# Routed results kept in slot order and gathered with addition on the way back

### What does this kernel compute?

```python
def _moe_forward(x, gate_w, w_gate_up, w_down, ws_gate_up, ws_down):
    # HIDDEN = 256, FFN = 176, N_EXPERTS = 64, TOP_K = 6, SHARED_FFN = 352
    logits = jnp.einsum('th,eh->te', x.astype(jnp.float32), gate_w.astype(jnp.float32))
    scores = jax.nn.softmax(logits, axis=-1)
    topk_w, topk_ids = jax.lax.top_k(scores, TOP_K)
    topk_w = topk_w / (jnp.sum(topk_w, axis=-1, keepdims=True) + EPS)
    comb = jnp.zeros((T, N_EXPERTS), dtype=x.dtype)
    comb = comb.at[jnp.arange(T)[:, None], topk_ids].add(topk_w.astype(x.dtype))
    gu = jnp.einsum('th,efh->tef', x, w_gate_up)
    g, u = (gu[..., :FFN], gu[..., FFN:])
    act = jax.nn.silu(g) * u
    act = act * comb[:, :, None]
    routed = jnp.einsum('tef,ehf->th', act, w_down)
    sgu = jnp.einsum('th,fh->tf', x, ws_gate_up)
    sg, su = (sgu[..., :SHARED_FFN], sgu[..., SHARED_FFN:])
    shared = jnp.einsum('tf,hf->th', jax.nn.silu(sg) * su, ws_down)
    return routed + shared
```

### What does the change do?

Results are stored tile by tile, in slot order, into `y_sorted` (159 x 128 rows), by plain DMAs from ScalarE. It is filled with zeros under the dense layer. The way back is by gathers: for each rank, from the last to the first, and each chunk, GpSimd waits until the last tile that this rank and chunk needs has been stored (`limit`, worked out in `route`), and gathers the rows with addition straight into `x_sb`, 128 rows at a time, 96 gathers in all. `add_parts` is gone: its shared experts run on TensorE ahead of the tile loop, and SyncE stores each chunk once its gathers have landed. Row gathers run up to 80 tiles ahead, into own buffers, `rows` and the work space lent by the shared experts. `route` accumulates the six ranks in one PSUM tile and needs no folding. The loops of ScalarE and VectorE are unrolled.

```diff
-FLIGHT = 12
+FLIGHT = 80
+GROUP = 8
+RESULTS = 8
+LANDING = 5
@@ mlp
+            sp.wait_ge(zero_set, 1)
+            sp.dma_start(sorted_dram.rearrange("(n p) d -> p n d", p=P),
+                         zero[:, :].unsqueeze(1).to_broadcast([P, NTILE, D])).then_inc(zero_stored, 16)
+            sp.wait_ge(zero_stored, 16)
@@ route, tensor
-                    ins = pe.matmul(ps_place(k), at_cell[:, k, i, :], at_tile[:, k, i, :],
-                                    start=i == 0, stop=i == NTT - 1)
-                ins.then_inc(turned_back, 1)
+                    ins = pe.matmul(ps_place, at_cell[:, k, i, :], at_tile[:, k, i, :],
+                                    start=k == 0 and i == 0, stop=k == TOP - 1 and i == NTT - 1)
@@ route, vector
+            dve.tensor_copy(plan.slots[:, :, 0:TOP], slot_i[:, :, 0:TOP])
+            dve.tensor_reduce(latest[:, :, :], tile_f[:, :, 0:TOP].rearrange("p (c i) k -> p c k i", i=CT), AX_X, ALU.max)\
+                .then_inc(latest_known, 1)
+            dve.tensor_reduce(last[:, :], ps_latest, AX_X, ALU.max).then_inc(last_known, 1)
-            for k in range(TOP):
-                fold(k)
...
+            dve.tensor_scalar(plan.limit[:, :], ps_last, 1.0, None, ALU.add)
+            dve.wait_ge(turned_back, 1)
+            dve.tensor_scalar(plan.source[:, :], ps_place, -1.0, 0.0, ALU.add, ALU.max)
@@ experts, tensor, ahead of the loop
+            for c in range(EARLY, NCH):
+                shared_gate_up(c, 0)
+                if c > EARLY:
+                    shared_down(c - 1)
+                for m in range(1, nm):
+                    shared_gate_up(c, m)
+            for n in range(2):
+                look_up(n)
+            pe.wait_ge(pads_set, 1)
+            shared_down(NCH - 1)
@@ experts, scalar
+            def store(n):
+                if not exists(n):
+                    return
+                act.wait_ge(y_copied, n + 1)
+                act.dma_start(sorted_dram[n * P:(n + 1) * P, :], y[n % LY][:, :]).then_inc(y_stored[n % LY], 16)
+
+            def place(n):
...
+                act.wait_ge(y_stored[n % LY], 16 * (n // LY + 1))
+                act.sem_inc(placed, 1)
+
+            for n in range(N_LATE):
+                shared_gate(n)
+            for n in range(-2, NTILE + 2 + LANDING):
+                copy_x(n + 2)
+                gate(n + 1)
+                store(n - 2)
+                place(n - 2 - LANDING)
@@ experts, gpsimd
             def fetch(n):
                 z = n % L
+                if n == n_own + NTT:
+                    pool.wait_ge(shared_made, NCH - EARLY)
                 if n >= L:
                     pool.wait_ge(x_turned, n - L + 1)
+                    pool.wait_ge(share_taken, n - L + 1)
+                pool.indirect_dma_start(out=x[z], out_offset=None, in_=rows_dram[:, :],
+                                        in_offset=bass.IndirectOffsetOnAxis(ap=plan.source[:, n:n + 1], axis=0))\
+                    .then_inc(x_loaded[z // GROUP], 16)
+
+            def gather(i, k, before):
+                if i % CT == 0:
+                    wait(pool, gathered[i // CT], 16 * CT * before)
+                pool.indirect_dma_start(out=x_sb[:, i, :], out_offset=None, in_=sorted_dram[:, :],
+                                        in_offset=bass.IndirectOffsetOnAxis(ap=plan.slots[:, i, k:k + 1], axis=0),
+                                        compute_op=ALU.add).then_inc(gathered[i // CT], 16)
+
+            for n in range(NTILE):
                 fetch(n)
+            pool.wait_ge(late_added, NCH - EARLY)
+            pool.wait_ge(early_added, EARLY)
+            for before, k in enumerate(reversed(range(TOP))):
+                for c in range(NCH):
+                    limit = plan.limit[0:1, c * TOP + k:c * TOP + k + 1]
+                    pool.wait_ge(placed, pool.value_load(limit, min_val=1, max_val=NTILE))
+                    pool.sem_inc(rank_placed, 1)
+                    pool.wait_ge(rank_placed, before * NCH + c + 1)
+                    for i in range(c * CT, (c + 1) * CT):
+                        gather(i, k, before)
@@ experts, sync, after the weights
+            for c in range(NCH):
+                sp.wait_ge(gathered[c], 16 * CT * TOP)
+                sp.dma_start(y_dram[c].rearrange("(i p) d -> p i d", p=P), x_sb[:, c * CT:(c + 1) * CT, :])\
+                    .then_inc(out_stored, 16)
+            sp.wait_ge(out_stored, 16 * NCH)
```

More of the change, by code:

```diff
@@ L1027, with mlp @@
 NORM_AT = NM - 6
-def mlp(nc, tag, x_sb, ident, xn, decoder, n_decoded, n_scaled):
+def mlp(nc, tag, x_sb, ident, xn, decoder, n_decoded, n_scaled, sorted_dram):
     turn_at = {NORM_AT + 1: 0, NORM_AT + 2: 1}
@@ L1039, in mlp @@
         gs = s.sbuf("gs", [P, 2, CHUNK])
+        zero = s.sbuf("zero", [P, D])
+        zero_set = s.sem("zero_set")
+        zero_stored = s.sem("zero_stored")
         inner = s.sbuf("inner", [P, RING, CHUNK])
@@ L1266, in __init__, with route @@
         self.end = s.sbuf("end", [P, NE], I32)
-def route(nc, tag, x_sb, rows, ident, ident_bf, gate_w, ws_gate_up, ws_down, rows_dram, plan, source, target, shared):
+        self.source = s.sbuf("source", [P, NTILE], U32)
+        self.slots = s.sbuf("slots", [P, NTT, 8], U32)
+        self.limit = s.sbuf("limit", [1, NCH * TOP], I32)
+def route(nc, tag, x_sb, rows, ident, ident_bf, gate_w, ws_gate_up, ws_down, rows_dram, plan, shared):
     xn_all = rows[:, :, 0:D]
@@ L1317, in route @@
         at_cell = s.sbuf("at_cell", [P, TOP, NTT, P], F16)
[L1318 to L1321, removed]
+        latest = s.sbuf("latest", [P, NCH, TOP])
+        last = s.sbuf("last", [NCH * TOP, 1])
         ps_a = s.psum("ps_a", [P, 2, S])
@@ L1362, in route @@
         turned_back = s.sem("turned_back")
+        latest_known = s.sem("latest_known")
+        last_known = s.sem("last_known")
+        last_turned = s.sem("last_turned")
         block = ctx.enter_context(nc.Block())
@@ L1367, in on_pool @@
             return k % 2 == 0
-        def ps_place(k):
-            return ps_a[:, k // 3, (k % 3) * NTILE:(k % 3 + 1) * NTILE]
+        ps_place = ps_a[:, 0, 0:NTILE]
+        ps_latest = ps_a[0:NCH * TOP, 1, D:D + P]
+        ps_last = ps_a[0:1, 1, D + P:D + P + NCH * TOP]
         @block.sync
@@ L1546, in turn_back, with turn_latest, turn_last @@
                 for i in range(NTT):
-                    ins = pe.matmul(ps_place(k), at_cell[:, k, i, :], at_tile[:, k, i, :],
-                                    start=i == 0, stop=i == NTT - 1)
-                ins.then_inc(turned_back, 1)
+                    ins = pe.matmul(ps_place, at_cell[:, k, i, :], at_tile[:, k, i, :],
+                                    start=k == 0 and i == 0, stop=k == TOP - 1 and i == NTT - 1)
+                if k == TOP - 1:
+                    ins.then_inc(turned_back, 1)
+            def turn_latest():
+                pe.wait_ge(latest_known, 1)
+                pe.transpose(ps_latest, latest[:, :, :].rearrange("p c k -> p (c k)"), ident[:, :])
+            def turn_last():
+                pe.wait_ge(last_known, 1)
+                pe.transpose(ps_last, last[:, :], ident[0:NCH * TOP, 0:NCH * TOP]).then_inc(last_turned, 1)
             turn(0)
@@ L1568, in _ @@
             gate_up(1, 2)
+            turn_latest()
             turn_owner()
@@ L1572, in _ @@
                 turn_back(k)
+                if k == TOP - 2:
+                    turn_last()
         @block.vector
@@ L1590, in mark_cells @@
                 ins.then_inc(cells_set, 1)
[L1592 to L1604, removed]
             dve.wait_ge(logits_done, NCH)
@@ L1675, in _, with experts @@
             mark_cells(3)
+            dve.tensor_reduce(last[:, :], ps_latest, AX_X, ALU.max).then_inc(last_known, 1)
             mark_cells(4)
             mark_cells(5)
-            for k in range(TOP):
-                fold(k)
[L1681 to L1689, removed]
+            dve.wait_ge(last_turned, 1)
+            dve.tensor_scalar(plan.limit[:, :], ps_last, 1.0, None, ALU.add)
+            dve.wait_ge(turned_back, 1)
+            dve.tensor_scalar(plan.source[:, :], ps_place, -1.0, 0.0, ALU.add, ALU.max)
+def experts(nc, tag, ident, w1, w2, rows_dram, sorted_dram, y_dram, plan, x_sb, rows, shared):
     R = PLACES
@@ L1693, in experts @@
     L = FLIGHT
+    LY = RESULTS
+    FS, sizes = shared.width, shared.sizes
+    nm = len(sizes)
     with ExitStack() as ctx:
         s = Scope(nc, ctx, tag)
-        x = [s.sbuf(f"x{z}", [P, ROW]) for z in range(L)]
+        work = s.sbuf("work", [P, 2 * (1 + nm) * CHUNK])
+        shared_gs = work[:, 0:2 * CHUNK].rearrange("p (z t) -> p z t", z=2)
+        shared_inner = work[:, 2 * CHUNK:].rearrange("p (z m t) -> p z m t", z=2, m=nm)
+        n_lent = work.shape[1] // ROW
+        n_own = L - NTT - n_lent
+        x = [s.sbuf(f"x{z}", [P, ROW])[:, :] for z in range(n_own)]
+        x += [rows[:, i, :] for i in range(NTT)]
+        x += [work[:, i * ROW:(i + 1) * ROW] for i in range(n_lent)]
```

(225 more changed lines are left out.)

138 lines of the change are left out of this document (13 added, 125 removed).

### What did one profiled run look like?

One profiled execution on the slowest core, in us unless ns is written; L12 is line 12 of the kernel. 1 busy time (PEld: TensorE's weight loads), 2 busy tenths in 40 slices (PEclk: granted clock), 3 DMA queues, 4 the chain that ended last, 5 costly groups with the idle time before them and its releaser, 6 DMA issues. The chain is left out here.

```text
span 1393.8 us, 21357 instructions
## 1 busy us (share of the span) xinstructions
PE 1253.9 (90%) x6241; PEld 882.5 (63%) x6241; DVE 772.9 (55%) x2026; ACT 451.0 (32%) x889; POOL 494.9 (36%) x594
## 2 busy tenths in 40 slices
PE   5879998988999999969799979669999999999975
PEld 3545555657888888846455546447777777777743
DVE  6658777846634343356445536735555555555556
ACT  2215554456523232222234422712222222222210
POOL 7003332343200000020300001857777777777720
PEclk9959999999999999989899989879999999999988
DMA  8798665601000000027543202076677666743248
GB/s 277 222 211 120 98 94 80 95 10 47 15 0 1 1 1 1 1 68 246 178 116 104 57 25 85 1 237 209 205 208 217 201 194 202 209 130 83 51 155 267
DMA packets 107295, 164.51 MB, mean 118 GB/s; under 512 B 24295, under 2 KB 56923, under 8 KB 107200
## 3 DMA queue, kind: packets, MB, share of 16 engines
q1 hardware_dynamic: 89824, 122.49, 33.5%
q0 software_dynamic: 15264, 38.69, 9.7%
q10 hardware_dynamic: 2112, 2.10, 0.4%
HBM read 122.43 MB, written 48.69 MB: 123 GB/s over the span
## 5 line engine op out<-in xcount | busy, mean ns | idle before, releaser
L1809 PE MATMUL experts_ps_gu<-experts_wgu,experts_xt 128*128 x636 | 227.3, 480 | 2.2 <-ACT experts_xt L1855 2.2
L941 DVE TENSOR_REDUCE att_mx<-att_ps 128x1 f32<-128x512 f32 (+3 forms) x240 | 151.8, 652 | 91.9 <-PE att_ps L739 53.3
L739 PE MATMUL att_ps<-stacks_ks,stacks_qs 96*128 96x512 f32 (+4 forms) x384 | 156.8, 476 | 31.0 <-PEq L165 16.4
L1938 POOL DMA_INDIRECT y_parts<-experts_y,moe_target x159 | 163.2, 1026 | 56.9 <-issue 35.7
L1932 POOL DMA_INDIRECT experts_x<-x_rows,moe_source x159 | 155.4, 978 | 58.3 <-issue 46.4
L1855 ACT ACTIVATE experts_xt<-experts_ps_x 128x256 f32<-128x256 f32 x159 | 61.1, 384 | 333.1 <-PE experts_ps_x L1798 327.2
L875 ACT ACTIVATE att_pt<-att_ps 128x1024 f32<-128x1024 f32 (+3 forms) x160 | 121.8, 764 | 135.1 <-PE att_ps L761 134.4
L1829 PE MATMUL experts_ps_y<-experts_wd,experts_ht 96*128 x636 | 163.7, 379 | 0.9 <-DVE experts_ht L1886 0.9
L1809 PEld LDWEIGHTS experts_ps_gu<-experts_wgu,experts_xt 128*128 128x128 f32 x636 | 108.7, 191 | 68.9 <-issue 35.7
L1886 DVE COPY experts_ht<-experts_ps_h 96x256 f32<-96x256 f32 x159 | 66.9, 421 | 120.8 <-PE experts_ps_h L1819 119.9
L739 PEld LDWEIGHTS att_ps<-stacks_ks,stacks_qs 96*128 96x128 f32 (+1 forms) x384 | 80.2, 214 | 83.0 <-issue 43.7
(11 more groups left out here) (224 smaller groups left out, 2234.2 us busy)
## 6 DMA issues: line engine op xcount, KB each, us to landing
experts_wgu<-L_ffn_w_gate_up SPq DMA_DIRECT2D x64, 352.0 KB, 3.5
stacks_qs<-q_parts SPq DMA_DIRECT2D x112, 128.0 KB, 3.4
stacks_ks<-k_parts SPq DMA_DIRECT2D x112, 128.0 KB, 4.2
experts_wd<-L_ffn_w_down SPq DMA_DIRECT2D x64, 192.0 KB, 4.3
combine_got<-y_parts SPq DMA_DIRECT2D x24, 512.0 KB, 8.9
v<-stacks_values SPq DMA_DIRECT2D x4, 1024.0 KB, 6.7
stacks_vs<-v SPq DMA_DIRECT2D x16, 256.0 KB
dense_words<-codes SPq DMA_DIRECT2D x3, 1024.0 KB, 10.0
```

Of the source, the lines that this page charges most:

```text
L739: ins = pe.matmul(out, qs[a][z][0:rows_a, h, i * P:(i + 1) * P], ks[a][z][0:rows_a, h, 0:width(i)], start=a == 0, stop=a == last_part and ...
L941: dve.tensor_reduce(mx[:, hs[0]:hs[-1] + 1, i], ps_1[:, (u.n * ng + g) % 2, 0:len(hs) * width(i)] .rearrange("p (h w) -> p h w", h=len(hs) ...
L1809: ins = pe.matmul(ps_gu[:, u.bank, 0:2 * FE], xt[:, u.bank, k, :], at_place(wgu, u, k), start=k == 0, stop=k == KD - 1)
L1938: pool.indirect_dma_start(out=parts_dram[:, :], out_offset=bass.IndirectOffsetOnAxis(ap=target[:, n:n + 1], axis=0), in_=y[n % L][:, :], i ...
```

### How long did it take before?

| | us |
|---|---|
| median of 3 runs | 1392.05 (1390.01 to 1392.78) |
| profiled execution, its own time | 1395.51 |
| its span in the profile | 1393.8 |
| TensorE busy | 1253.9 (90%) |
| VectorE busy | 772.9 (55%) |
| GpSimd busy | 494.9 (36%) |

### What happened to the run time?

The kernel now needs 1.2% more time.

The changed kernel takes 1409.39 us (median of 4 runs, 1407.7 to 1411.44) against 1392.41 us of the kernel before beside it. The ratio is 1.0121, 95% interval 1.0094 to 1.0147: the change makes the kernel slower by 1.2%. The profiled span is 1408.5 us against 1393.8 us.

What follows compares the result with a forecast made beforehand. TensorE was taken to pace the expert loop: late shared chunks end near 942, 9 us filling puts the fourth gate at about 951, last matmul about 1355, copy and store near 1359, gathers hidden. Predicted 1358 us, range 1348 to 1382.

Steps and rivals of the forecast that it cites:

- The loop and its start: Expert loop on TensorE: fourth gate moves from 930.1 to about 951, last matmul from 1334.2 to about 1355.
- the price of the shared experts in the old tail: Late shared chunks ahead of the loop: two more gate and up pairs and two downs, about 34 us from near 908.
- the folding saved in the routing: Before the late shared chunks: folding of ranks, about 4 us of VectorE, is gone, so they start near 908.
- a faster filling: From the first turn of rows to the fourth gate: 9 us instead of 12.2, rows and weights having long landed.
- The old tail of 59.6 us: Everything behind the loop, from 1334.2 to 1393.8, is removed; one copy and one store close it near 1359.
- the price of a gather: Adding gathers on GpSimd priced like a scatter, 1.28 us each (0.98 and 0.30 of issue); 48 take 61 us.
- The counter-case in the prediction: Adding gathers slower than scatters: at 2.5 us each the end comes at about 1411 us; slower side's chance 0.08.
- How many gathers are left late: Behind the empty tiles: three last ranks, 48 gathers, start near 1283, end near 1345; output out by 1353.
- Zeros under the dense layer: The zeros are stored while DMA is idle, under the dense layer; no size given.

### Why was the prediction wrong?

The main cause: the 96 gathers with addition occupy GpSimd for 1.55 us each and are issued every 1.85 us, where a plain indirect transfer takes 0.95 us and is issued every 1.25. The last 76 of them run without a gap from 1260.65 to 1401.4 us, 48 us beyond the end of the expert loop, and the output of the last chunk can't leave before. With the same gathers writing instead of adding, and nothing else changed, the kernel took 1367.8 us instead of 1409.4, and was 1.9% faster than the kernel before instead of 1.2% slower.

Point by point:

- **The loop and its start: right in kind, and near in size partly by luck.** The prediction put the fourth gate (the fourth tile's multiplication by its gate and up weights) at 951 and the last matmul at 1355, from the price of the shared experts in the old tail, the folding saved in the routing and a faster filling. They came at 945.3 and 1353.2. The gate came 5.7 us earlier than forecast: the shared experts began at 904.4 and not at 908, and took 32.2 us and not 34. The loop behind it was taken as unchanged, but took 407.9 us where it took 404.1 before. The two misses partly cancel. The 404.1 us over 156 tiles are 2.59 us each; the prediction's 2.57 is the spacing of most single tiles. What slows some tiles of the changed kernel to 2.7 us and more stays open.
- **The old tail of 59.6 us goes, and almost nothing replaces it: wrong, because of the gathers.** The new tail is 55.3 us, nearly as long as the old one, so the 19 us ahead of the loop were not paid for.
- **The step that failed is the price of a gather.** The sum took 1.28 us for each, from a plain scatter of 1 KB rows. The measured spacing is 1.85 us. Over 76 gathers the 0.57 us make about 43 us, of the 51 us by which the time of 1409 lies above the predicted 1358. The counter-case in the prediction, gathers slower when they add, was the true mechanism. That its 1411 us lies near the measured time is luck: it took 2.5 us a gather, too dear, for a series of 48, too short. The side on which it lay had got a chance of 0.08. No row of the trace before showed an adding transfer, and the range did not allow for that.
- **How many gathers are left late: too low.** The prediction let only the last three ranks, 48 gathers, start at 1283. Gathers are issued rank by rank and chunk by chunk, each waiting for the last tile that its chunk needs, and GpSimd idled for 36, 24 and 17 us in such waits. At 1260.65 only 20 were issued. The 49th came at about 1313 (28 spacings on). With the gathers writing instead of adding it still came at about 1299 and the last at 1358.7, not at 1345; this, with the output behind it, is why that run took 1368 and not 1358. So about 10 us of the error belong to the backlog and about 42 us (1409.4 less 1367.8) to the addition.
- **Zeros under the dense layer: right.** One store of 20352 KB landed in 63 us, from about 349 to 412; in that stretch the kernel before moved 10 GB/s up to 383 and 1 GB/s behind it.
- **What the addition costs is not moved bytes.** With 512 bytes of each row instead of 1024 the instruction kept its 1551 ns. With 64 rows instead of 128 it took 1423 ns. So it is largely a fixed price of the instruction on GpSimd, nearly 1.3 us by an estimate that draws the line through the two row counts on to none. The Trainium skill, page Perfetto Trace Analysis, section DMA Instruction — SWDGE (GPSIMD), says that the recorded end of such an instruction is when the last descriptor is written, not when the data has moved. The trace agrees: an adding gather took 1.55 us, its data landed 3.9 us after the issue, and half the bytes did not shorten it. The Trainium skill, page DMA: Bandwidth & Descriptors, section SWDGE vs HWDGE vs iDMA, ties accumulation to GpSimd's queue, so another engine could not share this work as it stands; no run here shows that.
- **What the shared experts cost ahead of the loop.** With them left out altogether the kernel took 1404.1 us, and its span shrank by only 6.6 us for 32 us less of TensorE work. 17.5 us of that work covers a wait for the first rows, so the loop begins only 14.8 us earlier, and 8.1 us of these are lost again: without the work the loop begins at half the granted clock and stalls later on stores. So their move is a minor part of the outcome; the gathers' pace decides it.

Left open: whether fewer gathers, each naming several rows per partition, would share the fixed price, and what GpSimd does in the added 0.6 us. A plain gather of 64 rows was not run, so how the added 0.6 us itself depends on the rows is open too.

### What carries over to other kernels?

Price an indirect transfer with addition as an operation of its own, from a trace that has one: here it took GpSimd 1.55 us against 0.95, with little less for half the rows and nothing less for half the bytes, and the sum over all of them was 178 us of one engine's queue. When work is to hide behind a loop, draw its queue in order of issue: what counts is how many instructions are left when the waits stop, times the spacing, and not how many depend on the last tiles. And when a result is wanted from adding gathers, keep in mind that VectorE did the same adding in the kernel before in 24 instructions of 1.22 us, behind 24 reads of 512 KB (line of the tail of the kernel before):

```profile
L2057 DVE TENSOR_TENSOR all_x<-all_x,combine_got 128x1024 f32<-128x1024 f32 x24 | 29.3, 1222 | 12.9 <-DMA combine_got<-y_parts 11.3
```

### What did the runs show of the hardware?

- The price of a gather with addition is nearly fixed: 1551 ns with 128 rows of 1024 or of 512 bytes, 1423 ns with 64 rows, against 952 ns for 128 rows of 1024 bytes without addition.
- It also splits its data more finely. The page's line of GpSimd's queue counts packets and MB of the whole kernel. With 255 plain transfers (the run with writing gathers) it shows

```profile
q0 software_dynamic: 12240, 38.65, 10.5%
```

  that is 48 packets each. In the kernel after it shows

```profile
q0 software_dynamic: 21456, 38.65, 13.6%
```

  The 159 fetches at 48 leave 13824 packets for 96 adding gathers, 144 each. With 64 rows it shows

```profile
q0 software_dynamic: 15312, 32.36, 10.2%
```

  that is, by the same sum, 80 each: 128 + 16 and 64 + 16, which reads as one packet for each row and 16 more. The adding gathers thus take a larger share of the DMA engines for the same bytes, though not all of it. The packets do not explain the price: 64 of them fewer went with 128 ns less, 2 ns each, so the 96 more than in a plain gather make 0.19 us by this estimate, of the 0.60 us.
- TensorE busy with other work in front of the loop kept the granted clock up: 0.94 in the window 900 to 930 of the kernel after, against 0.50 in the same window with the late shared experts left out, where it idled for 17.5 us first, with first gates of 2.71 us instead of 1.45.
- With fetches of rows far ahead the DMA engines are nearly full: 0.96 of their time at 277 GB/s in the window 1000 to 1100 after, against 0.70 at 208 GB/s before. TensorE was still busy in all of that window. Single tiles that take 2.7 us and more stand in it and outside it, so they are not shown to come from the traffic.
